# Layer 1 experts gathered tile by tile with tables turned between rounds; layer 2 queries turned inside the scan

## The chip, the cores and the metric

The kernel runs on the 8 cores of one Trainium2 chip. Every core runs the same program on its own 512 tokens of width 128. The metric is the device time in microseconds (us) of the slowest core. Each core has TensorE (PE, matmuls), VectorE (DVE), ScalarE (ACT), GpSimd (POOL) and SyncE (SP, which issues the DMAs here). Each engine works through its own list of instructions in order, and semaphores order the engines against each other.

## The reference, cut to what matters

Four layers, each with a mixer (half a) and a feed-forward part (half b). Two halves are touched.

```python
# layer 1, half b: two of eight experts for each token, 64 places per expert and group of 256 tokens
probs = softmax(xg @ w_router); _gate, idx = top_k(probs, 2)
priority = cumsum(expert_mask) * expert_mask - 1          # place of a token in its expert's queue
dispatch = one_hot(priority, 64); combine = probs[..., None] * dispatch
expert_in = einsum('gth,gtec->gech', xg, dispatch)
h = gelu(einsum('gech,ehf->gecf', expert_in, wi)); expert_out = einsum('gecf,efh->gech', h, wo)
out = einsum('gech,gtec->gth', expert_out, combine)

# layer 2, half a: attention (16 heads, 4 key heads, width 8) beside a selective scan of 128 states
q, k = rope(rms(x @ Wq, qn_w)), rope(rms(x @ Wk, kn_w))
attn_out = softmax(q @ k.T / sqrt(8)) @ v @ Wo
def step(h, (dt, bt, ct, xt)):                            # over the 512 tokens
    h = exp(dt * A) * h + dt * bt * xt; y = sum(h * ct)
x1 = x + 0.5 * attn_out + 0.5 * (y + x * Dp) @ Wout       # then a gated feed-forward part
```

## The kernel before

**Layer 1, half b** (`layer1_ffn`). NT = 4 tiles of 128 tokens, E = 8 experts. DVE makes `sent[:, j]` (line 1096), a 0/1 table of 128 tokens by 8 experts by 128 places, for j = 0 to 3. POOL makes `comb[:, j]` from it (line 1031), the same table weighted by `probs`; `comb` has two buffers. PE gathers each expert's rows (line 962): for each half of the experts, four float32 matmuls over the tiles into one PSUM bank. A 128x512 float32 matmul is recorded as two passes. Then PE turns the eight half tables of `comb` (line 974, four transposes each) and ACT copies each to `combT` (line 1013). Only after that does the loop over the experts begin: `wi` (line 982), gelu on ACT (line 1019), `wo` (line 991), the result copied by DVE (line 1100). At the end 32 matmuls of `combT` and `results` (line 998) give the output.

**Layer 2, half a** (`layer2_mixer`). DVE works through the front: projections, norms, `qk_norm` (line 1562), rope, splitting queries and keys in three bf16 parts, then the scan's inputs. PE turns 4 key heads and 16 query heads (line 1256, `identb` as the moving operand), through two banks that ACT (line 1412) and DVE (line 1639) copy out in turn. The scan covers 128 states as 64 pairs. For each pair POOL makes two input rows (line 1467) from a row of B that SP loads, broadcast to all partitions (`in_row`, line 1500); ACT makes two decay rows in PSUM (line 1423, a single buffer, so they wait for the scan of the pair before); DVE scans (line 1693, `scan`) and multiplies by the C row (line 1704, `read_out`). That C row is spread over the partitions by PE (line 1264, `spread_out`) from `grouped`, which SP fills with 12 small copies (line 1493). In the pairs named SHARED, POOL does the second product (line 1479) from `out_row` (line 1507). PE adds the products up (line 1329, `add`).

Attention's 64 score tiles are hung on the pairs by `steps`: one tile in even pairs, two in odd ones, from pair 0 on (`highest`, line 1645, is the DVE's share of a tile; `scores`, line 1273, the PE's, issued one tile ahead), and after the tiles two attention steps a pair. The orders on PE, DVE and ACT are written out by hand in this loop:

```python
for p, step in enumerate(steps):          # VectorE
    if step: highest(step[0])
    read_out(p)
    for t in step[1:]: highest(t)
    for t in step: attend(t)
    if p + 1 < PAIRS: scan(p + 1)
```

Of the kernel before, what the change touches and what calls it, by code (L numbers as in the profile page):

```python
# [889 lines left out]
def layer1_ffn(nc, m):  # L890
# [4 lines left out]
    with ExitStack() as ctx:  # L895
# [38 lines left out]
        with nc.Block() as block:  # L934
            @block.tensor
            def _(pe):
# [22 lines left out]
                for half in range(2):  # L959
                    for j in range(NT):  # L960
                        pe.wait_ge(sent_ready, j + 1)
                        ins = nc.tensor.matmul(bank[half][:, :], m.h[:, j, :], sent[:, j, 4 * half:4 * half + 4, :],
                                               start=(j == 0), stop=(j == NT - 1))
                    ins.then_inc(rows_made, 1)
                for j in range(NT):
                    pe.wait_ge(comb_ready, j + 1)
                    for half in range(2):
                        k = 2 * j + half
                        if j == 0:
                            pe.wait_ge(rows_ready, half + 1)  # L970
                        else:
                            pe.wait_ge(combT_ready, k - 1)
                        for e in range(4):
                            ins = nc.tensor.transpose(bank[half][:, e * P:(e + 1) * P], comb[:, j % 2, 4 * half + e, :],
                                                      m.ident[:, :])
                        ins.then_inc(comb_turned, 1)
# [25 lines left out]
            @block.scalar  # L1002
            def _(act):
                act_statistics(act, nc, m, L)
                act_copy_hT(act, nc, m, L, bank[7])
                act.wait_ge(shifted_ready, 1)
                nc.scalar.activation(probs[:, :, :], probs[:, :, :], ACT.Exp).then_inc(exps_ready, 1)
                for half in range(2):
                    act.wait_ge(rows_made, half + 1)
                    nc.scalar.activation(rows[:, 4 * half:4 * half + 4, :], bank[half][:, :], ACT.Copy).then_inc(rows_ready, 1)  # L1010
                for k in range(2 * NT):
                    act.wait_ge(comb_turned, k + 1)
                    nc.scalar.activation(combT[:, k // 2, 4 * (k % 2):4 * (k % 2) + 4, :], bank[k % 2][:, :], ACT.Copy)\
                        .then_inc(combT_ready, 1)
                for e in range(E):
                    act.wait_ge(hidden_made, e + 1)
                    if e >= 2:
                        act.wait_ge(expert_made, e - 1)
                    nc.scalar.activation(hidden[:, e % 2, :, :], bank[2 + e % 2][:, :], ACT.Gelu_apprx_tanh)\
                        .then_inc(hidden_ready, 1)  # L1020

            @block.gpsimd
            def _(pool):
                nc.gpsimd.tensor_copy(ones[:, :], m.ones[:, :])  # L1024
                nc.gpsimd.tensor_copy(upto[:, :], m.upto[:, :]).then_inc(constants_ready, 1)
                pool.wait_ge(probs_ready, 1)
                for j in range(NT):
                    pool.wait_ge(sent_ready, j + 1)
                    if j >= 2:
                        pool.wait_ge(comb_turned, 2 * (j - 1))  # L1030
                    nc.gpsimd.tensor_tensor(comb[:, j % 2, :, :], sent[:, j, :, :],
                                            bc(probs[:, j, :].unsqueeze(2), [P, E, P]), ALU.mult).then_inc(comb_ready, 1)

            @block.vector
            def _(dve):
# [62 lines left out]
                for e in range(E):  # L1098
                    dve.wait_ge(expert_made, e + 1)
                    nc.vector.tensor_copy(results[:, e, :], bank[4 + e % 2][:, 0:P]).then_inc(expert_ready, 1)  # L1100
# [4 lines left out]
def layer2_mixer(nc, m):  # L1105
# [24 lines left out]
    busy = len([step for step in steps if step and step[0] < TILES])  # L1130
# [8 lines left out]
    with ExitStack() as ctx:  # L1139
# [9 lines left out]
        part_copied = [L.counter(f"part_copied{i}") for i in range(2)]  # L1149
# [4 lines left out]
        scan_inputs, rows_split, rows_grouped = L.counter("scan_inputs"), L.counter("rows_split"), L.counter("rows_grouped")  # L1154
# [55 lines left out]
        value_bank = [m.bank[6 - g % 2] for g in range(KV)]  # L1210

# [13 lines left out]
        with nc.Block() as block:  # L1225
            @block.tensor
            def _(pe):
# [22 lines left out]
                pe.wait_ge(split_ready, 1)  # L1250
                for i in range(QK):
                    if i >= 2:
                        pe.wait_ge(part_copied[i % 2], i // 2)
                    for j in range(NT):
                        split = k_split[:, j * KV + i, :] if i < KV else q_split[:, j * H + i - KV, :]
                        ins = nc.tensor.matmul(bank[i % 2][0:USED, j * P:(j + 1) * P], split, identb[:, :], start=True, stop=True)
                    ins.then_inc(parts_turned, 1)
                for i in range(2):
                    pe.wait_ge(part_copied[i], QK // 2)
# [7 lines left out]
                def scores(t):  # L1267
                    if t >= TILES:
                        return
                    h, j = divmod(t, NT)  # L1270
                    if t:
                        pe.wait_ge(top_ready, t)
# [3 lines left out]
                def attend(t):  # L1276
                    u = t - LAG
                    if u + 1 >= 0 and (u + 1) % SET == 0 and (u + 1) // SET < KV:
                        g = (u + 1) // SET
                        pe.wait_ge(shift_ready, g + 1)  # L1280
                        if g >= 2:
# [31 lines left out]
                def spread_out(p):  # L1313
# [3 lines left out]
                    if p not in SHARED:  # L1317
                        pe.wait_ge(top_ready, TILES)
                    rows = out_rows(p)
# [13 lines left out]
                scores(0)  # L1333
                pe.wait_ge(rows_grouped, 16 * PARTS * N // GROUP)
                spread_out(0)
                for p, step in enumerate(steps):
                    if step:
                        scores(step[0] + 1)
# [6 lines left out]
                    if p:  # L1345
                        add(p - 1)
# [33 lines left out]
            def _(act):  # L1380
# [28 lines left out]
                for i in range(0, QK, 2):  # L1409
                    act.wait_ge(parts_turned, i + 1)  # L1410
                    turned = k_turned[0:USED, i, :] if i < KV else q_turned[0:USED, i - KV, :]
                    nc.scalar.activation(turned, bank[0][0:USED, :], ACT.Copy).then_inc(part_copied[0], 1)
                for i in range(2):
                    act.wait_ge(part_copied[i], QK // 2)
# [9 lines left out]

                decays(0)
# [59 lines left out]
            def _(sp):  # L1485
# [4 lines left out]
                sp.wait_ge(rows_split, 1)  # L1490
                for g in range(N // GROUP):
                    for k in range(PARTS):
                        sp.dma_start(grouped[k * GROUP:(k + 1) * GROUP, g, :], parts[g * GROUP:(g + 1) * GROUP, k, :])\
                            .then_inc(rows_grouped, 16)
# [16 lines left out]
            def _(dve):  # L1511
# [48 lines left out]
                for j in range(NT):  # L1560
                    for lo, hi, k in ((0, H, 0), (H, QK, 1)):
                        nc.vector.tensor_tensor(heads[:, j, lo:hi, :], heads[:, j, lo:hi, :],
                                                bc(w['qk_norm'][:, k * HD:(k + 1) * HD].unsqueeze(1), [P, hi - lo, HD]), ALU.mult)
# [72 lines left out]
                for i in range(1, QK, 2):  # L1636
                    dve.wait_ge(parts_turned, i + 1)
                    turned = k_turned[0:USED, i, :] if i < KV else q_turned[0:USED, i - KV, :]
                    nc.vector.tensor_copy(turned, bank[1][0:USED, :]).then_inc(part_copied[1], 1)
# [1042 lines left out]
```

## Time and profile before

| what | value |
|---|---|
| median of 3 runs | 960.1 us (959.1 to 961.19) |
| profiled execution | 957.04 us, span of its slowest core (core 3) 955.3 us |
| spans of the eight cores | 948.2 to 955.3 us |
| busy in the span, core 3 | DVE 671.5, PE 573.8, ACT 423.9, POOL 290.4 us |
| `scan` (L1693) | 84 instructions, 147.2 us, first at 314.0, last at 575.2 us |

The span runs from the first to the last instruction of a core; the device time holds 1.7 us more. Times in the rows below are microseconds from the span's start, all of core 3. A row of the timeline gives start, length, engine, line, operation, output and inputs, count, and in brackets how long the engine sat idle before it and what ended that. "x10" merges ten instructions in a row.

### The profile page before, as it was taken

The numbers are of one execution on the slowest core, as the hardware profiler recorded it, in microseconds if no ns is written. First come the engines' busy times: TensorE is split into PE (matmuls) and PEld (weight loads), VectorE is DVE, ScalarE is ACT, GpSimd is POOL, SyncE is SP. The second block draws the span as 40 slices with busy tenths as digits, with TensorE's granted clock in tenths as the row PEclk, the third lists the DMA queues.
The fourth block names the chain that finished last, engine by engine and source line by source line (L and its number), as shares of the span: only waits on it lengthen the run. The fifth ranks groups of instructions, "written<-read, shape, count | busy, mean of one in ns | idle before, by whom it ended". The sixth has DMA issues, their size and how long they took to land. (4 is left out here: it accounts for less than half of the span.)

```text
span 955.3 us, 10173 instructions; the slowest of 8 cores (948.2 to 955.3 us)
## 1 busy us (share of the span) xinstructions
PE 573.8 (60%) x2670; PEld 307.5 (32%) x2670; DVE 671.5 (70%) x1983; ACT 423.9 (44%) x1070; POOL 290.4 (30%) x289
## 2 busy tenths in 40 slices
PE   4499569648446577988888967688961000000475
PEld 2367543227424122322333323435641000000264
DVE  4721446360375899999998894586757999999655
ACT  3244147504224334544545542265634666666112
POOL 1000000021000998978988770110004222210100
PEclk9789869859865699999999998677875555555565
DMA  9400230000003998889886660000000000000100
GB/s 277 140 1 1 82 94 1 1 0 2 1 1 99 220 220 186 175 166 194 174 175 157 143 112 1 0 1 1 1 1 1 1 0 1 1 1 1 44 1 11
DMA packets 27218, 64.21 MB, mean 67 GB/s; under 512 B 3724, under 2 KB 6680, under 8 KB 27032
## 3 DMA queue, kind: packets, MB, share of 16 engines
q1 hardware_dynamic: 27160, 63.56, 29.2%
q8 instruction: 21, 0.34, 0.2%
q14 instruction: 37, 0.30, 0.1%
HBM read 62.37 MB, written 0.79 MB: 66 GB/s over the span
## 5 line engine op out<-in xcount | busy, mean ns | idle before, releaser
L1467 POOL TENSOR_TENSOR L_W<-l2a_in_row,l2a_uT 128x512 f32<-128x512 f32 x128 | 160.8, 1284 | 53.6 <-DMA l2a_in_row<-l2a_row_store 53.6
L1693 DVE TENSOR_TENSOR_SCAN L_W<-psum,L_W 128x1024 f32<-128x1024 f32 (+1 forms) x84 | 147.2, 1773 | 15.2 <-ACT psum L1423 13.8
L1329 PE MATMUL psum<-l2a_products,ident 128*128 128x512 f32 x256 | 130.8, 637 | 0.0
L2195 ACT ACTIVATE l3a_ring<-l3a_pre 128x32 f32<-128x32 f32 x512 | 106.0, 232 | 49.1 <-DVE l3a_pre L2244 48.6
L1423 ACT ACTIVATE psum<-l2a_deltaT,side_by_side 128x511 f32<-128x511 f32 x128 | 83.9, 683 | 96.6 <-DVE L_W L1693 96.5
L2244 DVE TENSOR_TENSOR_SCAN l3a_pre<-psum,l3a_ring 128x64 f32<-128x64 f32 x512 | 121.1, 278 | 4.7 <-POOL l3a_ring L2205 0.8
L2181 PE MATMUL psum<-turned,l3a_xr 128*128 128x128 f32 x8 | 2.1, 441 | 157.3 <-DVE l3a_xr L2256 157.3
L1479 POOL TENSOR_TENSOR l2a_products<-L_W,l2a_out_row 128x512 f32<-128x512 f32 x52 | 66.1, 1272 | 43.5 <-DVE L_W L1693 42.9
L2205 POOL TENSOR_TENSOR l3a_ring<-l3a_x_in,side_by_side 128x256 f32<-128x256 f32 x64 | 39.2, 625 | 89.4 <-DVE l3a_pre L2244 78.3
L1329 PEld LDWEIGHTS psum<-l2a_products,ident 128*128 128x128 f32 x256 | 50.6, 203 | 48.3 <-issue 43.2
L1024 POOL CAST l1b_ones<-ones 128x128 bf16<-128x128 f32 x1 | 0.3, 289 | 186.3 <-SPq L934 186.3
L1437 ACT ACTIVATE l2a_exps<-psum 128x512 f32<-128x512 f32 x64 | 38.2, 597 | 41.7 <-PE psum L1295 41.7
L2181 PEld LDWEIGHTS psum<-turned,l3a_xr 128*128 128x128 f32 x8 | 1.8, 327 | 158.0 <-DVE l3a_xr L2256 158.0
L2235 DVE SCALAR_TENSOR_TENSOR l3a_scrap<-l3a_ring,l3a_c_sum 128x64 f32<-128x64 f32 x256 | 51.4, 201 | 0.2 <-ACT l3a_ring L2195 0.2
L1704 DVE TENSOR_TENSOR l2a_products<-L_W,psum 128x512 f32<-128x512 f32 (+1 forms) x64 | 50.0, 781 | 1.0 <-DVE L_W L1693 0.4
L1273 PE MATMUL psum<-l2a_k_turned,l2a_q_turned 72*128 72x512 bf16 x64 | 26.3, 410 | 33.0 <-DVE l2a_top L1645 31.1
L1645 DVE TENSOR_REDUCE l2a_top<-psum 128x1 f32<-128x512 f32 x64 | 43.0, 672 | 2.6 <-PE psum L1273 2.5
L244 PE MATMUL psum<-ident,h 128*128 128x128 f32 x28 | 7.7, 430 | 55.3 <-DVE h L230 55.3
L648 DVE SCALAR_TENSOR_TENSOR l0b_y<-psum,l0b_gates,l0b_y 128x128 f32<-128x128 f32 x32 | 9.0, 345 | 44.2 <-PE psum L561 44.2
L1264 PE MATMUL psum<-l2a_grouped,l2a_three_hot 96*128 96x512 bf16 x76 | 28.5, 401 | 15.5 <-DVE l2a_products L1704 15.5
L817 ACT ACTIVATE l1a_weights<-psum 128x512 f32<-128x512 f32 x64 | 33.7, 601 | 8.5 <-PE psum L771 8.4
L599 ACT ACTIVATE l0b_hidden<-psum,cols 128x512 f32<-128x512 f32 x32 | 22.0, 687 | 30.6 <-PE psum L570 30.0
(549 smaller groups left out, 1204.2 us busy)
## 6 DMA issues: line engine op xcount, KB each, us to landing
l2a_in_row<-l2a_row_store SPq DMA_DIRECT2D x64, 512.0 KB, 6.0
l2a_out_row<-l2a_row_store SPq DMA_DIRECT2D x52, 256.0 KB, 6.2
side_by_side<-in_side_by_side_dram SPq DMA_DIRECT2D x1, 2321.0 KB
L_W<-in_L_ffn_W_dram SPq DMA_DIRECT2D x1, 2048.0 KB
L_W<-in_L_ffn_wi_dram SPq DMA_DIRECT2D x1, 2048.0 KB, 8.9
l0a_wmod<-in_L_wmod_dram SPq DMA_DIRECT2D x4, 384.0 KB, 7.9
l3b_mask<-_ffn_attention_mask_dram SPq DMA_DIRECT2D x1, 1024.0 KB, 6.5
turned<-in_turned_dram SPq DMA_DIRECT2D x1, 512.0 KB, 6.6
```

Of the source, the lines that this page charges most:

```text
L1329: ins = nc.tensor.matmul(total[:, :], m.ident[:, :], products[:, p % SUMMED, i, :], start=(p == 0 and i == 0), stop=(p == PAIRS - 1 and i ...
L1423: nc.scalar.activation(decay[:, i, 1:T], deltaT[:, 1:T], ACT.Exp, scale=w['L2_A'][:, n:n + 1]).then_inc(decay_ready, 1)
L1437: nc.scalar.activation(exps[:, u % SLOTS, :], shifted_bank[:, :], ACT.Exp, scale=float(HD ** -0.5))\
L1467: nc.gpsimd.tensor_tensor(inputs[:, n % INPUTS, :], in_row[:, p % LOADS_IN, n % 2, :], uT[:, :], ALU.mult)\
L1479: nc.gpsimd.tensor_tensor(products[:, p % SUMMED, 1, :], state[p % STATES][:, 1, :], out_row[:, k % ROWS_OUT, :], ALU.mult).then_inc(pool_ ...
L1645: nc.vector.reduce_max(top[:, j, h:h + 1], score_bank[:, :], axis=AX.X).then_inc(top_ready, 1)
L1693: nc.vector.tensor_tensor_scan(state[p % STATES][:, rows, :].rearrange(both), decay[:, rows, :].rearrange(both), inputs[:, at + rows.start ...
L1704: nc.vector.tensor_tensor(products[:, p % SUMMED, rows, :], state[p % STATES][:, rows, :], out_rows(p), ALU.mult).then_inc(read, 1)
L2195: nc.scalar.activation(ring[:, (t + 1) % RING, own, 0], pre[:, own, 1], ACT.Tanh).then_inc(step_done[c], 1)
L2205: nc.gpsimd.tensor_tensor(ring[:, t % RING:t % RING + BATCH, :, 1], bc(x_in[:, t:t + BATCH].unsqueeze(2), [P, BATCH, S]), bc(w['L3_Bm'][:, ...
L2235: nc.vector.scalar_tensor_tensor(out=scrap[:, t % 2, :], in0=ring[:, (t + 1) % RING, :, 0], scalar=1.0, in1=c_sum[:, :], op0=ALU.mult, op1 ...
L2244: nc.vector.tensor_tensor_scan(pre[:, own, :].rearrange(flat), decay[:, own, :].rearrange(flat), ring[:, t % RING, own, :].rearrange(flat) ...
```

## The change

In layer 1 the gathering loop is turned round (tiles outside, halves inside), POOL waits for all four `sent` tables before it weights the first, the eight turned tables move in between the rounds of the expert loop, and DVE copies them instead of ACT.

In layer 2 the front turns only the 4 keys, each into a bank of its own (5, 6, 7, 2), and DVE copies them once the scan's inputs are made. Queries are turned in the scan: four ahead of pair 0, two in each of the pairs 1 to 6, all copied by ACT. The first two pairs carry no score tile (`FIRST`), so that every tile sits two pairs later; SHARED has 53 pairs instead of 52. SP issues the first four `in_row` loads ahead of the 12 `grouped` copies, and PE waits for each group of these by itself. `qk_norm` becomes two instructions instead of eight.

```diff
 # layer1_ffn, PE
-                for half in range(2):
-                    for j in range(NT):
-                        pe.wait_ge(sent_ready, j + 1)
+                for j in range(NT):
+                    pe.wait_ge(sent_ready, j + 1)
+                    for half in range(2):
                         ins = nc.tensor.matmul(bank[half][:, :], m.h[:, j, :], sent[:, j, 4 * half:4 * half + 4, :],
...
+                def turn_table(k):
+                    pe.wait_ge(comb_ready, k // 2 + 1)
+                    if k >= 2:
+                        pe.wait_ge(combT_ready, k - 1)
+                    for e in range(4):
+                        ins = nc.tensor.transpose(bank[k % 2][:, e * P:(e + 1) * P], comb[:, k // 2 % 2, 4 * (k % 2) + e, :],
...
                 for e in range(E + 1):
                     if e < E:
+                        if e % 4 == 0:
+                            pe.wait_ge(rows_ready, e // 4 + 1)
...
+                    if e == 0:
+                        pe.wait_ge(rows_ready, 2)
+                    if e < 2 * NT:
+                        turn_table(e)
 # POOL
-                for j in range(NT):
-                    pool.wait_ge(sent_ready, j + 1)
+                pool.wait_ge(sent_ready, NT)
+                for j in range(NT):
 # DVE, in the expert loop; the same copy leaves ACT
+                    if e < 2 * NT:
+                        dve.wait_ge(comb_turned, e + 1)
+                        nc.vector.tensor_copy(combT[:, e // 2, 4 * (e % 2):4 * (e % 2) + 4, :], bank[e % 2][:, :])\
+                            .then_inc(combT_ready, 1)
 # layer2_mixer
+    FIRST = 2
-        n = 1 + p % 2 if t < TILES else 2
+        n = 0 if p < FIRST else 1 + p % 2 if t < TILES else 2
+    def turned_in(p):
+        begin = 0 if p == 0 else KV + 2 * (p - 1)
+        return range(min(KV + begin, QK), min(KV + (KV if p == 0 else begin + 2), QK))
 # PE, front
                 pe.wait_ge(split_ready, 1)
+                pe.wait_ge(abs_ready, 1)
+                pe.wait_ge(gates_ready, 2)
+                for i in range(KV):
+                    turn(i)
+                pe.wait_ge(keys_copied, KV)
                 pe.wait_ge(scan_inputs, 1)
 # PE, scan
-                scores(0)
-                pe.wait_ge(rows_grouped, 16 * PARTS * N // GROUP)
+                turn_queries(0)
                 spread_out(0)
                 for p, step in enumerate(steps):
                     if step:
+                        if step[0] == 0:
+                            scores(0)
                         scores(step[0] + 1)
...
                     if p:
+                        turn_queries(p)
                         add(p - 1)
 # ACT
                 decays(0)
+                copy_queries(0)
                 for p, step in enumerate(steps):
                     if p + 1 < PAIRS:
                         decays(p + 1)
+                    if p:
+                        copy_queries(p)
 # SP: this block stood ahead of the loop, with one counter for all groups
+                    if i == LOADS_IN - 1:
+                        sp.wait_ge(rows_split, 1)
+                        for g in range(N // GROUP):
+                            for k in range(PARTS):
+                                sp.dma_start(grouped[k * GROUP:(k + 1) * GROUP, g, :], parts[g * GROUP:(g + 1) * GROUP, k, :])\
+                                    .then_inc(rows_grouped[g], 16)
 # DVE
-                for j in range(NT):
-                    for lo, hi, k in ((0, H, 0), (H, QK, 1)):
-                        nc.vector.tensor_tensor(heads[:, j, lo:hi, :], heads[:, j, lo:hi, :],
+                for lo, hi, k in ((0, H, 0), (H, QK, 1)):
+                    nc.vector.tensor_tensor(heads[:, :, lo:hi, :], heads[:, :, lo:hi, :],
...
-                for i in range(1, QK, 2):
+                for i in range(KV):
                     dve.wait_ge(parts_turned, i + 1)
...
```

## Rows read from the trace of the kernel before

**Rows 1.** Expert stage by stretch: PE, PEld, DVE, ACT, POOL busy; clock; DMA share, GB/s.
```profile
206.40:210.30 3.90, 3.78 (x4) 1.12 (x4) 3.90 (x4) 0.00 (x0) 3.74 (x2) 0.52 0.00 0
210.30:213.20 2.90, 1.12 (x2) 0.30 (x2) 2.90 (x2) 0.00 (x0) 1.83 (x1) 1.00 0.00 0
213.20:217.00 3.80, 3.74 (x5) 1.65 (x6) 0.01 (x1) 0.60 (x1) 0.00 (x0) 0.55 0.00 0
219.40:225.70 6.30, 4.40 (x33) 3.32 (x32) 0.00 (x0) 4.12 (x8) 3.75 (x2) 1.00 0.01 3
```
**Rows 2.** Timeline of the expert stage.
```profile
205.18 8.03 DVE L1096 TENSOR_TENSOR l1b_sent<-count_up,l1b_place 128x1024 f32<-128x1024 f32 x4
206.56 5.57 POOL L1031 TENSOR_TENSOR l1b_comb<-l1b_sent,l1b_probs 128x1024 f32<-128x1024 f32 x2 [16.52 <-DVE l1b_sent L1096]
213.26 6.26 PE L962 MATMUL psum<-l1b_sent,h 128*128 128x512 f32 x10 [1.71 <-DVE l1b_sent L1096]
221.01 3.75 POOL L1031 TENSOR_TENSOR l1b_comb<-l1b_sent,l1b_probs 128x1024 f32<-128x1024 f32 x2 [8.88 <-PE psum L974]
224.81 1.09 PE L974 MATMUL psum<-ident,l1b_comb 128*128 128x128 f32 x8 [0.76 <-POOL l1b_comb L1031]
226.61 1.28 ACT L1019 ACT_TABLE_LOAD   x1
227.91 1.09 ACT L1019 ACTIVATE l1b_hidden<-psum 128x512 f32<-128x512 f32 x2
241.42 0.29 DVE L1100 COPY l1b_results<-psum 128x128 f32<-128x128 f32 x1 [0.66 <-PE psum L991]
```
**Rows 3.** Line 1096 by itself: duration in ns, min/median/max.
```profile
L1096 DVE TENSOR_TENSOR l1b_sent<-count_up,l1b_place x4: 1220/2068/2919, 205.2 to 210.3; 128x1024 f32<-128x1024 f32 x4
```
**Rows 4.** Timeline of the mixer's front and first pairs.
```profile
275.55 1.30 DVE L1562 TENSOR_TENSOR l2a_qkv<-l2a_qkv,repeated 128x128 f32<-128x128 f32 x8
293.38 0.69 DVE L1624 TENSOR_TENSOR L_W<-L_W,l2a_parts 128x512 f32<-128x512 f32 x1 [0.73 <-DMA l2a_row_store<-L_W]
295.90 7.39 SPq L1493 DMA_DIRECT2D l2a_grouped<-l2a_parts  x12
296.73 0.69 DVE L1632 TENSOR_TENSOR l2a_uT<-l2a_deltaT,l2a_xnT 128x512 f32<-128x512 f32 x1
297.54 0.69 DVE L1639 CAST l2a_k_turned<-psum 72x512 bf16<-72x512 f32 x1
303.33 2.28 SPq L1500 DMA_DIRECT2D l2a_in_row<-l2a_row_store  x4
309.74 7.41 POOL L1467 TENSOR_TENSOR L_W<-l2a_in_row,l2a_uT 128x512 f32<-128x512 f32 x6 [53.60 <-DMA l2a_in_row<-l2a_row_store]
312.58 1.30 ACT L1423 ACTIVATE psum<-l2a_deltaT,side_by_side 128x511 f32<-128x511 f32 x2
314.01 2.29 DVE L1693 TENSOR_TENSOR_SCAN L_W<-psum,L_W 128x1024 f32<-128x1024 f32 x1 [3.00 <-ACT psum L1423]
317.60 1.26 POOL L1479 TENSOR_TENSOR l2a_products<-L_W,l2a_out_row 128x512 f32<-128x512 f32 x1 [0.45 <-DMA l2a_out_row<-l2a_row_store]
317.76 2.29 DVE L1693 TENSOR_TENSOR_SCAN L_W<-psum,L_W 128x1024 f32<-128x1024 f32 x1 [0.29 <-ACT psum L1423]
```
**Rows 5.** From issue to landing, all transfers of the tile `l2a_out_row`.
```profile
DMA to landing us min/median/max: 4.0/6.2/11.8
```
**Rows 6.** The same for the tile `l2a_grouped`.
```profile
DMA to landing us min/median/max: 1.8/1.9/1.9
```
**Rows 7.** A stretch of the front's turning, columns as in rows 1.
```profile
303.30:309.70 6.40, 4.63 (x36) 3.46 (x35) 3.36 (x5) 2.75 (x5) 0.00 (x0) 0.50 0.83 213
```
**Rows 8.** Timeline: the first `add` matmuls of the scan.
```profile
322.49 3.62 PE L1329 MATMUL psum<-l2a_products,ident 128*128 128x512 f32 x4
```
**Rows 9.** Timeline: VectorE in the last two pairs.
```profile
570.61 2.33 DVE L1693 TENSOR_TENSOR_SCAN L_W<-psum,L_W 128x512 f32<-128x512 f32 x2
576.47 0.69 DVE L1704 TENSOR_TENSOR l2a_products<-L_W,psum 128x512 f32<-128x512 f32 x1
```

More of the change, by code:

```diff
@@ L1129, in layer2_mixer @@
     assert t >= ITERATIONS
-    busy = len([step for step in steps if step and step[0] < TILES])
+    busy = 1 + max(p for p, step in enumerate(steps) if step and step[0] < TILES)
+    def turned_in(p):
+        begin = 0 if p == 0 else KV + 2 * (p - 1)
+        return range(min(KV + begin, QK), min(KV + (KV if p == 0 else begin + 2), QK))
     SHARED = [p for p in range(PAIRS) if p < busy or p % 5 in (1, 3)]
@@ L1148, in layer2_mixer @@
         split_ready, parts_turned = L.counter("split_ready"), L.counter("parts_turned")
-        part_copied = [L.counter(f"part_copied{i}") for i in range(2)]
+        keys_copied, query_copied = L.counter("keys_copied"), L.counter("query_copied")
         in_made, sel_ready, sel_used = L.counter("in_made"), L.counter("sel_ready"), L.counter("sel_used")
@@ L1153, in layer2_mixer @@
         abs_ready, log_ready = L.counter("abs_ready"), L.counter("log_ready")
-        scan_inputs, rows_split, rows_grouped = L.counter("scan_inputs"), L.counter("rows_split"), L.counter("rows_grouped")
+        scan_inputs, rows_split = L.counter("scan_inputs"), L.counter("rows_split")
+        rows_grouped = [L.counter(f"rows_grouped{g}") for g in range(N // GROUP)]
         scores_made, top_ready, shifted_made, exps_ready = (L.counter(n) for n in
@@ L1248, in _, with turn @@
                 nc.tensor.matmul(bank[5][:, :], w['L2_Wg'][:, :], xnT[:, :], start=True, stop=True).then_inc(gates_made, 1)
[L1250 to L1253, printed above, removed]
+                def turn(i):
+                    to = key_bank[i] if i < KV else query_bank[i % 2]
                     for j in range(NT):
                         split = k_split[:, j * KV + i, :] if i < KV else q_split[:, j * H + i - KV, :]
-                        ins = nc.tensor.matmul(bank[i % 2][0:USED, j * P:(j + 1) * P], split, identb[:, :], start=True, stop=True)
+                        ins = nc.tensor.matmul(to[0:USED, j * P:(j + 1) * P], split, identb[:, :], start=True, stop=True)
                     ins.then_inc(parts_turned, 1)
-                for i in range(2):
-                    pe.wait_ge(part_copied[i], QK // 2)
+                pe.wait_ge(split_ready, 1)
+                pe.wait_ge(abs_ready, 1)
[3 more added lines that the diff above has]
+                pe.wait_ge(keys_copied, KV)
                 pe.wait_ge(scan_inputs, 1)
@@ L1331, in add, with turn_queries @@
                     ins.then_inc(summed, 1)
-                scores(0)
-                pe.wait_ge(rows_grouped, 16 * PARTS * N // GROUP)
+                def turn_queries(p):
+                    for i in turned_in(p):
+                        if i >= KV + 2:
+                            pe.wait_ge(query_copied, i - KV - 1)
+                        turn(i)
+                turn_queries(0)
                 spread_out(0)
@@ L1408, in _ @@
                 nc.scalar.activation(softplus[:, :], softplus[:, :], ACT.Ln, bias=1.0).then_inc(log_ready, 1)
[L1409 to L1414, printed above, removed]
+                act.wait_ge(scan_inputs, 1)
                 nc.scalar.activation(decay[:, :, 0], m.ones[:, 0:2], ACT.Copy, scale=0.0)
@@ L1423, in decays, with copy_queries @@
                         nc.scalar.activation(decay[:, i, 1:T], deltaT[:, 1:T], ACT.Exp, scale=w['L2_A'][:, n:n + 1]).then_inc(decay_ready, 1)
+                def copy_queries(p):
+                    for i in turned_in(p):
+                        act.wait_ge(parts_turned, i + 1)
+                        nc.scalar.activation(q_turned[0:USED, i - KV, :], query_bank[i % 2][0:USED, :], ACT.Copy)\
+                            .then_inc(query_copied, 1)
                 decays(0)
+                copy_queries(0)
                 for p, step in enumerate(steps):
@@ L1634, in _ @@
                 dve.sem_inc(scan_inputs, 1)
-                for i in range(1, QK, 2):
+                for i in range(KV):
                     dve.wait_ge(parts_turned, i + 1)
-                    turned = k_turned[0:USED, i, :] if i < KV else q_turned[0:USED, i - KV, :]
-                    nc.vector.tensor_copy(turned, bank[1][0:USED, :]).then_inc(part_copied[1], 1)
+                    nc.vector.tensor_copy(k_turned[0:USED, i, :], key_bank[i][0:USED, :]).then_inc(keys_copied, 1)
                 def highest(t):
```

42 lines of the change are left out of this document (17 added, 25 removed).

## Prediction, written before the result

> **What bounds the kernel now.** I read four views, in this order. The table of busy time says that no engine is busy for the whole span, so the stages have to be read one by one. The stretches of the expert stage [rows 1] show who works when: the reader is to see that PE gathers at the lower clock level in two pieces (granted 0.52, then 0.55, about 1.2 GHz), with the higher level (2.4 GHz) between them and after them, and that from 219.4 to 225.7 us four engines pass the eight tables round while no expert is computed. The timeline of that stage [rows 2] gives the chain: `sent` on DVE to 213.21, gathering on PE to 219.52, tables to 225.9, a table load on ACT, gelu from 227.91, the last expert at 241.42. The timeline of the mixer [rows 4] shows a front that is one chain on DVE to 297.4 (`uT`), after which nothing that the scan needs is done on DVE, yet the scan begins only at 314.01. Two things hold it. POOL's input rows begin at 309.74, released by the first `in_row` load, which SP issued at 303.33 because 12 small copies of 0.6 us each stood ahead of it [rows 4]. The decay rows on ACT begin at 312.58, behind the turning of 16 queries. From 314 to 577 us DVE is the bound, pair by pair, so that what is won at the scan's first pairs is kept unless a pair stalls.
>
> **Experts: gathering.** The first `sent` took 1220 ns, the longest 2919 [rows 3], and POOL's weighting stood beside the long ones from 206.56 [rows 2]. With POOL held back until all four are made, four times 1.22 end at about 210.0 instead of 213.21. PE then has 16 passes without a gap from 206.4. What a pass costs follows from the ten that ended the gathering: 3.74 us of them at the lower level and 2.52 at the higher [rows 1, 2]; with a high pass at half a low one, that is 0.88 and 0.44. Before, the clock rose 3.9 us after PE began, and fell again when PE stood waiting for a tile [rows 1]. Without the wait I take one rise at 210.3: 4.4 passes until then, 11.6 after, end at 215.4 instead of 219.5. If no rise came the end would be 220.5; if it came at once, 213.5.
>
> **Experts: the loop.** ACT copies the two halves of the rows as PE finishes them (two activations of this size took 1.09 [rows 2]), the second at 216.0. The table load of 1.28, which before followed the last table copy at 226.61, follows here, and the first gelu starts at 217.3 instead of 227.91: 10.6 earlier. PE still has the same `wi` and `wo` matmuls behind it, without gaps, plus seven of the eight tables (the first is turned while ACT works). Two tables took 1.09 [rows 2], tail included; I take 0.5 each, so 3.5 more. Sum: 7.1 earlier. The bounds are 0.43 and 0.55 a table, 6.7 to 7.6. What else the loop takes in is hidden: DVE's copy of 0.69 (price of the cast of the same size in [rows 4]) beside a round of some 2.3 us in which DVE did one copy of 0.29 [rows 2]; POOL's weighting, 1.9 a tile [rows 2], two tiles before the loop and one every second round. Without that cover a table costs up to 0.7 more a round, 5 in all. With the gathering's bounds the stage gives 2 to 9.
>
> **Front.** `qk_norm` took 1.30 [rows 4] in eight instructions. Two do the same elements: 512 for the queries, for which a product of that size is 0.69 (line 1632 in [rows 4]), and 128 for the keys, at most 0.3. It saves 0.3 to 0.6; I take 0.4, as DVE is the chain here. PE's new waits (`abs_ready`, `gates_ready`) cost nothing: DVE wants the turned keys only after `uT`, at 297.4. Then DVE copies four keys, 0.6 to 0.7 each, to 300.0; ACT's table load and two decays (1.28 and 1.30 [rows 2, 4]) run beside it to 300.2, and four queries, two on the way at a time, to 303.2.
>
> **First pairs.** The stores of the rows had landed at 293.35, where line 1624 went on [rows 4]. SP issues `in_row` there, ten us earlier. Before, 6.4 us lay between issue and POOL's start; so POOL begins at 299.8, two input rows of 1.24 make 302.3, and the scan of pair 0 runs from 302.3 to 304.6, against 314.01. Now its `read_out` needs `grouped`, and behind that wait on DVE stands the scan of pair 1. The copies are issued from 295.9 as before, but on SP's queue they are behind 2 MB of `in_row`. Such a transfer was seen before: the `out_row` load behind the four took 11.8 us where the median is 6.2 [rows 5], landing at 317.5 [rows 4], and the fourth `in_row` must have landed about 2.5 before it (256 KB at the 213 GB/s of [rows 7] is 1.2, plus issue), at 315, 11.7 after the first issue. So the first three copies land at about 305.6 instead of 1.9 us after issue [rows 6]; PE spreads (0.6), and the product runs at 306.2. A stall of 1.6. The bounds are nothing, if the copies pass, and 4, if they also wait for each other in the queue. The Trainium skill (DMA: Bandwidth & Descriptors, Queues, rings and completion order) says that each DMA engine takes the descriptors of a ring in order, and that a later write may still finish sooner. That speaks against moving the copies back; the row agrees that a late transfer waits, and by the second half of the rule the sum would come out 1.6 better.
>
> Pair 1 scans at 306.9, pair 2 at 310.6 (a pair without a tile costs a scan of 2.29 and ACT's 1.30 with handover, 3.75, the same as pair 0 before with one tile: its scan waited 0.29 for ACT [rows 4]). So a pair without a tile saves nothing against one with a single tile. Then a second stall: PE issues `scores(0)` only in pair 2, behind two turned queries and `add(0)`. PE stood at granted 0.50 in all of the turning, though busy for 4.63 of 6.4 us [rows 7], and the first adds took 3.62 [rows 8]. From the product of pair 1 at 309.9: spread 0.6, two queries 0.9, add 3.4, scores 0.6, so `highest(0)` starts at 315.4 where the scan ended at 312.9. A stall of 2.5, bounds 0.5 (clock risen) and 3. Pair 3, which carries what pair 1 carried before, scans at 316.4 against 317.76: 1.35 earlier.
>
> From there the pairs repeat those of before, two places later, and the last two are no longer needed: 6.55 us from 570.61 to the end of the product at 577.16 [rows 9]. Turned queries in pairs 2 to 6 cost ACT two copies a pair (1.2), which still fit behind the decays; I take 0.5 in all, bounds 0 and 6 (each of four pairs held 1.5 by a late add). The mixer's sum: 1.35 + 6.55 - 0.5 = 7.4, and 0.4 in front.
>
> **Sum.** 7.1 + 0.4 + 7.4 = 14.9 off 957.04 for the profiled execution. That one was 3.1 below the median of the runs, 960.1; against the median I predict 945.2.
>
> **Rivals.** *A: the first pairs stall longer* (copies at 308 or later, the clock low through pair 6). For it: the granted 0.50 in [rows 7]. Against it: ACT and PE have room in these pairs. Cost 3 to 6 more: 948 to 951. *B: the copies pass the loads and the clock rises early in the scan*: 1.6 and 2 better, 941.6. For it [rows 6], against it [rows 5]. *C: the expert stage wins little*, because the clock rises late or the tables hold the rounds: 2 to 3 instead of 7, so 950. Against it: granted 1.00 while the tables were turned, at 4.40 us busy of 6.3 [rows 1]. *D, on the other side: slower, because PE stays at the lower level from the gathering through the loop.* Between the first gelu's end, 228.5, and 241.4 PE ran 14 groups of four matmuls, 0.92 each [rows 2]. At half the clock the gathering ends at 220.5, two `wi` groups and a table pass by 225.3, and 14 groups of 1.85 and seven tables of 1.0 put the last expert at 258; the output, 32 matmuls or eight such groups, takes another 7.4. Lost 24, won 7.8 in the mixer and its front: 976. It decides once it holds for a third of that time, where the 7.8 are gone. For it: the clock fell within the 1.7 us that PE waited before 213.26 [rows 1, 2]. Against: the new order has no such wait. *E: the change does not move the end*, since the scan is held by POOL or the loads: 957 to 961; POOL idled behind DVE's scans and the loads never held it after the first, so little speaks for it.
>
> **How the numbers follow.** Forecast (942.5 to 947.5) 0.5, A 0.2, B 0.12, C 0.08, E 0.04, D 0.06. The range that leaves out D, E and the far ends of A and B is 940.5 to 951.5. No change means within 0.2%, 1.9 us, about what measurements of this kernel can tell. Faster 0.90, same 0.04, slower 0.06.
>
> **What would show it.** Right: `sent` at four times 1.2 and one rise of the clock in the gathering; first gelu near 217, last result near 234; first scan near 295 (302.3 less the 7.5 won ahead of it); idle time of DVE before the first product, ended by the spreading; idle before the first `highest`; the scan's end 15 earlier. Wrong: rounds of the loop longer than 2.5, gelu waiting, pairs above 4.2 us after pair 4, or POOL waiting for `in_row`.

## The result, and the profile of the changed kernel

| | before | changed | ratio |
|---|---|---|---|
| median, us | 959.67 (959.1 to 961.19, 4 runs) | 947.77 (946.08 to 951.86, 4 runs) | 0.988 [0.9843, 0.9916] |
| profiled execution, us | 957.04 | 946.08 (span 944.4, core 2) | |

The change saves 11.9 us of the predicted 14.9. The time lies inside the range, 2.6 above the forecast and 0.3 above the forecast's own range. Executions in which one die of the chip ran at a lower granted clock (two of e2's ten, one of e6's four, two of e8's four, one of e10's five) are left out of the figures below.

The cores reach a stage up to 6 us apart, so I split the time by stretches that each core begins and ends itself, and take the mean of eight cores:

| stretch | before | changed | difference | predicted |
|---|---|---|---|---|
| first `sent` to the first use of the experts' output | 43.5 | 36.6 | -6.9 | -7.1 |
| from there to `uT` | 47.4 | 46.8 | -0.7 | -0.4 |
| `uT` to the first scan | 17.3 | 4.4 | -12.9 | -11.7 |
| first scan to the end of the last product | 263.3 | 271.7 | +8.4 | +4.3 |
| sum | | | -12.0 | -14.9 |

The first two stretches came out near their terms. The third won 1.2 more than predicted and the last lost 4.1 more, and these two make the miss.

**Expert stage.** Timeline of the changed kernel, core 2 (columns as in [rows 2]):

```profile
210.21 4.63 DVE L1097 TENSOR_TENSOR l1b_sent<-count_up,l1b_place 128x1024 f32<-128x1024 f32 x4
211.49 9.73 PE L962 MATMUL psum<-l1b_sent,h 128*128 128x512 f32 x16 [3.73 <-DVE l1b_sent L1097]
215.00 3.75 POOL L1032 TENSOR_TENSOR l1b_comb<-l1b_sent,l1b_probs 128x1024 f32<-128x1024 f32 x2 [19.93 <-DVE l1b_sent L1097]
220.40 0.60 ACT L1015 ACTIVATE l1b_rows<-psum 128x512 f32<-128x512 f32 x1 [16.66 <-PE psum L962]
...
221.88 1.28 ACT L1020 ACT_TABLE_LOAD   x1
...
225.02 0.29 DVE L1102 COPY l1b_results<-psum 128x128 f32<-128x128 f32 x1 [1.64 <-PE psum L992]
225.45 0.69 DVE L1105 COPY l1b_combT<-psum 128x512 f32<-128x512 f32 x1
227.24 0.29 DVE L1102 COPY l1b_results<-psum 128x128 f32<-128x128 f32 x1 [1.09 <-PE psum L992]
...
239.69 0.29 DVE L1102 COPY l1b_results<-psum 128x128 f32<-128x128 f32 x1 [0.20 <-PE psum L992]
```

Busy time by windows, same core (columns as in [rows 1]):

```profile
211.40:216.70 5.30, 5.21 (x6) 2.19 (x7) 3.44 (x4) 0.00 (x0) 1.70 (x1) 0.50 0.00 0
216.70:220.50 3.80, 3.80 (x10) 1.71 (x9) 0.00 (x0) 0.10 (x1) 2.05 (x2) 0.99 0.00 0
220.50:240.00 19.50, 18.87 (x162) 17.94 (x160) 7.87 (x16) 7.06 (x11) 3.79 (x2) 1.00 0.01 2
...
305.00:312.50 7.50, 5.11 (x14) 2.31 (x14) 2.29 (x1) 2.94 (x5) 4.72 (x4) 0.51 0.99 242
312.50:318.00 5.50, 4.03 (x18) 1.49 (x16) 5.22 (x7) 2.38 (x4) 5.50 (x6) 1.00 1.03 273
```

The reader is to see `sent` at 1.16 us each once POOL stands still, the gathering in one piece with one rise of the clock, and rounds of 2.22 us in which DVE's table copy (0.69) hides. On this core the clock rose 5.2 us after PE began, against 3.9 in the prediction; over the cores the gathering took 9.1 us, and 9.0 was predicted.

**First pairs.** Timeline, same core, in order of time:

```profile
290.77 1.75 SPq L1531 DMA_DIRECT2D l2a_in_row<-l2a_row_store  x4
293.37 8.59 SPq L1537 DMA_DIRECT2D l2a_grouped<-l2a_parts  x12
294.19 0.69 DVE L1669 TENSOR_TENSOR l2a_uT<-l2a_deltaT,l2a_xnT 128x512 f32<-128x512 f32 x1
295.00 7.39 POOL L1503 TENSOR_TENSOR L_W<-l2a_in_row,l2a_uT 128x512 f32<-128x512 f32 x6 [40.94 <-DVEq L1670]
...
297.85 2.29 DVE L1730 TENSOR_TENSOR_SCAN L_W<-psum,L_W 128x1024 f32<-128x1024 f32 x1 [0.37 <-ACT psum L1450]
...
301.22 0.69 DVE L1741 TENSOR_TENSOR l2a_products<-L_W,psum 128x512 f32<-128x512 f32 x1 [1.07 <-PE psum L1282]
301.94 2.29 DVE L1730 TENSOR_TENSOR_SCAN L_W<-psum,L_W 128x1024 f32<-128x1024 f32 x1
302.01 1.98 SPq L1544 DMA_DIRECT2D l2a_out_row<-l2a_row_store  x1
305.69 2.29 DVE L1730 TENSOR_TENSOR_SCAN L_W<-psum,L_W 128x1024 f32<-128x1024 f32 x1 [0.74 <-ACT psum L1450]
307.44 1.26 POOL L1515 TENSOR_TENSOR l2a_products<-L_W,l2a_out_row 128x512 f32<-128x512 f32 x1 [5.05 <-DMA l2a_out_row<-l2a_row_store]
308.85 3.68 PE L1353 MATMUL psum<-l2a_products,ident 128*128 128x512 f32 x4 [2.38 <-POOL l2a_products L1515]
312.78 0.69 DVE L1682 TENSOR_REDUCE l2a_top<-psum 128x1 f32<-128x512 f32 x1 [4.80 <-PE psum L1293]
313.99 2.28 DVE L1730 TENSOR_TENSOR_SCAN L_W<-psum,L_W 128x1024 f32<-128x1024 f32 x1
```

On this core and two others POOL now waits for `uT`: it starts 0.8 us after the instruction that makes `uT` starts. On the other five cores it still waits for the first `in_row`, which the prediction named as a sign of being wrong, and starts 1.2 to 3.4 us after that instruction. Core 6, timeline:

```profile
292.56 3.74 POOL L1503 TENSOR_TENSOR L_W<-l2a_in_row,l2a_uT 128x512 f32<-128x512 f32 x3 [43.50 <-DMA l2a_in_row<-l2a_row_store]
```

The stall ahead of the first product ends with the copies: the third of them landed 5.8 to 8.8 us after its issue (1.8 to 1.9 in the kernel before), and on every core PE spread the row within 0.1 us of that landing.

The second stall is the news: SP took 8.59 us to issue the 12 copies, so the first `out_row` went out only at 302.01; POOL's first product waited 5.05 us for it, `add(0)` waited for that product and ran at the lower clock level, and the first score stood behind `add(0)` on PE. Over the cores DVE waited 2.15 us ahead of the first product (1.07 to 3.47) and 3.6 ahead of the first `highest` (1.72 to 5.24).

**Later pairs.** After every 16th tile VectorE splits the finished maxima into three bf16 parts: one sign change, three casts and two subtractions of 128x16. One such split, timeline of the changed kernel, core 2:

```profile
491.56 0.68 DVE L1741 TENSOR_TENSOR l2a_products<-L_W,psum 128x512 f32<-128x512 f32 x1
492.34 0.17 DVE L1691 TENSOR_SCALAR l2a_top<-l2a_top 128x16 f32<-128x16 f32 x1
492.38 4.96 POOL L1503 TENSOR_TENSOR L_W<-l2a_in_row,l2a_uT 128x512 f32<-128x512 f32 x4
492.58 1.14 DVE L1695 CAST l2a_shift<-l2a_top 128x16 bf16<-128x16 f32 x1
493.80 1.14 DVE L1698 TENSOR_TENSOR l2a_top<-l2a_top,l2a_shift 128x16 f32<-128x16 f32 x1
495.01 1.17 DVE L1695 CAST l2a_shift<-l2a_top 128x16 bf16<-128x16 f32 x1
496.25 1.13 DVE L1698 TENSOR_TENSOR l2a_top<-l2a_top,l2a_shift 128x16 f32<-128x16 f32 x1
497.46 0.20 DVE L1695 CAST l2a_shift<-l2a_top 128x16 bf16<-128x16 f32 x1
```

The same cast lasts 0.20 with POOL idle and 1.14 beside one of POOL's products (1.24). Lined up pair by pair with the kernel before, most pairs have the same length to 0.1 us, but this one, pair 44, took 9.2 us on every core against 7.3 of pair 42 before. Rows of that split in the kernel before, core 3:

```profile
495.72 2.53 POOL L1467 TENSOR_TENSOR L_W<-l2a_in_row,l2a_uT 128x512 f32<-128x512 f32 x2
495.92 1.15 DVE L1658 CAST l2a_shift<-l2a_top 128x16 bf16<-128x16 f32 x1
497.15 1.15 DVE L1661 TENSOR_TENSOR l2a_top<-l2a_top,l2a_shift 128x16 f32<-128x16 f32 x1
498.37 0.20 DVE L1658 CAST l2a_shift<-l2a_top 128x16 bf16<-128x16 f32 x1
501.79 1.27 POOL L1479 TENSOR_TENSOR l2a_products<-L_W,l2a_out_row 128x512 f32<-128x512 f32 x1 [3.54 <-DVE L_W L1693]
```

There POOL makes two input rows and then waits for the scan whose second product it does; here it makes four in a row, and two more of VectorE's operations fall beside them. The list SHARED accounts for it: after the last pair with a score tile it holds only pairs whose number leaves 1 or 3 when divided by 5. Pair 43, next after the split before, is in it; pair 45, next after the split now, is not, so POOL has no product to wait for. This is read from the code and these rows; no run here changes the list by itself.

The small operations sum to 11.9 us a core before and 14.1 after (mean of the cores); 1.9 of the 2.2 between them lie in this last split (5.0 for 3.1) and 0.35 in the first (3.7 for 3.4). With every one at its shortest (0.174, 0.202 and 0.184 us) the 24 would take 4.6.

### The profile page after: what moved, and what is told of

It is laid out like the page before. It is cut to its first block and busy times, and to the rows that moved or that the text cites. A ratio compares the mean times of both kernels' runs of the same rounds, so it can differ in the third digit from the quotient of the medians.

```text
span 944.4 us, 10189 instructions; the slowest of 8 cores (936.6 to 944.4 us)
## 1 busy us (share of the span) xinstructions
PE 561.4 (59%) x2669; PEld 301.1 (32%) x2669; DVE 671.9 (71%) x1977; ACT 421.8 (45%) x1068; POOL 288.8 (31%) x290
## 5 line engine op out<-in xcount | busy, mean ns | idle before, releaser
L1730 DVE TENSOR_TENSOR_SCAN L_W<-psum,L_W 128x1024 f32<-128x1024 f32 (+1 forms) x82 | 147.2, 1813 | 12.6 <-ACT psum L1450 11.3
```

The costliest lines, as they stand in the source:

```text
L1730: nc.vector.tensor_tensor_scan(state[p % STATES][:, rows, :].rearrange(both), decay[:, rows, :].rearrange(both), inputs[:, at + rows.start ...
```

## The experiments

Each kernel stands beside runs of the kernel before on the same chip: 960.1 us beside e1 to e4, 957.3 beside e5 to e8, 955.4 beside e9 to e11; the first two rows are the pair of the result. So ratios can be compared between these groups, medians only within one. The columns on scans and small operations are means of the eight cores in the profiled execution.

| kernel | median, us | ratio to before | first to fourth scan | first to last scan | split on VectorE |
|---|---|---|---|---|---|
| before | 959.67 | | | 261.3 | 11.9 |
| changed | 947.77 | 0.988 [0.9843, 0.9916] | 15.9 | 269.8 | 14.1 |
| e1 experts only | 952.36 | 0.9916 [0.9899, 0.9934] | | 261.1 | 11.8 |
| e2 mixer only | 955.1 | 0.9948 [0.9934, 0.9961] | | 271.5 | 14.2 |
| e3 one group first | 946.63 | 0.9861 [0.9837, 0.9885] | 13.9 | 267.0 | 13.8 |
| e4 score ahead of add | 947.46 | 0.9868 [0.9852, 0.9884] | 13.3 | 269.9 | 16.4 |
| e5 split on POOL | 928.88 | 0.9704 [0.9688, 0.972] | 16.0 | 250.9 | none |
| e6 e3 and e4 | 943.6 | 0.9858 [0.984, 0.9876] | 12.3 | 266.8 | 14.5 |
| e7 group from ScalarE | 945.84 | 0.9878 [0.9857, 0.9898] | 13.7 | 267.4 | 14.1 |
| e8 fill ahead of gathering | 945.26, 947.12 | none given | | 269.6 | 14.3 |
| e9 before, split on POOL | 938.88 | 0.9835 [0.9816, 0.9855] | | 244.6 | none |
| e10 e5, e6 and e8 | 923.3 | 0.9668 [0.9649, 0.9687] | 11.8 | 246.6 | none |
| e11 one tile-free pair | 945.74 | 0.9907 [0.9871, 0.9943] | 13.6 | 266.9 | 16.0 |

**e1 and e2: each half alone.** e1 has the changed `layer1_ffn` in the kernel before; e2 the old one in the changed kernel.

> Layer 1 as changed, layer 2 as before. If the two halves add up, this alone wins what the expert stage won in the trace of the changed kernel (from the first sent to the output matmuls 29.8 us against 36.6, so 6.8): about 953. Rival: the stage's gain is eaten by a later start of something in layer 2 (weights, clock), then under 3 and about 958.

> Layer 1 as before, layer 2 as changed. From the scan's inputs to the last product the changed kernel took 275.8 us against 280.4, and the front 0.4 less: 5.0 won, about 955. If the first pairs were worth what was predicted (7.8), 952. Rival: the gain of the mixer came from the experts' earlier end only by accident of phase, then 958 or more.

0.84% (8.1 us) and 0.52% (5.0 us) add up to 1.36%, against 1.2% for both: within the intervals the halves add up. e1's stage took 36.6 us from `sent`, as in the changed kernel; what fell short is the mixer, 5.0 of its 7.8.

**e3: one group of copies ahead of the first `out_row`.** Groups 1 to 3 follow later.

```diff
                     if i == LOADS_IN - 1:
                         sp.wait_ge(rows_split, 1)
-                        for g in range(N // GROUP):
-                            for k in range(PARTS):
+                    if i in GROUP_AT:                     # {3: 0, 8: 1, 11: 2, 14: 3}
+                        g = GROUP_AT[i]
+                        for k in range(PARTS):
```

> The changed kernel with only the first three of the twelve grouped copies ahead of the first out_row load; the others go between later loads. Theory: the second stall (VectorE idle 4.8 us before the first highest) comes from the out_row load of pair 0, which stands behind nine copies that nobody needs yet on SyncE's queue; GpSimd's product, then add(0), then scores(0) follow it. Expected: that load issued some 6 us earlier, the idle 2.4 us or less, time 2.4 lower, about 945.4. Rival: the stall is the slow add(0) at the lower clock alone; then the idle stays 4 to 5 us and the time does not move.

SP's queue in e3's timeline, core 2:

```profile
293.32 1.84 SPq L1540 DMA_DIRECT2D l2a_grouped<-l2a_parts  x3
295.21 0.58 SPq L1547 DMA_DIRECT2D l2a_out_row<-l2a_row_store  x1
...
312.31 0.69 DVE L1685 TENSOR_REDUCE l2a_top<-psum 128x1 f32<-128x512 f32 x1 [2.35 <-PE psum L1295]
```

The load is issued 6.8 us earlier in the span, and the wait ahead of the first `highest` falls from 3.6 to 2.1 over the cores, 2.35 on this one against 4.80. So 1.5 us of it was the late `out_row`. First to last scan falls by 2.8; in the device time the intervals overlap.

**e4: the first score ahead of the first add** (PE's order in pair 1).

```diff
                     if step:
-                        if step[0] == 0:
-                            scores(0)
                         scores(step[0] + 1)
...
                     if p:
                         turn_queries(p)
+                        if p == FIRST - 1:
+                            scores(0)
                         add(p - 1)
```

> The changed kernel with scores(0) issued ahead of add(0) on TensorE. Theory: the first tile waits only for its place behind add(0); ahead of it the idle before the first highest is nothing, and as scores(1) is now behind add(0), some 1.3 us come back one tile later: 3.5 won, about 944.3. Rival: the first tile is late for its query or its bank; then the idle stays.

The wait ahead of the first `highest` is gone on all cores, the fourth scan comes 2.6 us earlier, and yet first to last scan is unchanged. The split in pair 12 shows where it went (timeline, core 5; the POOL rows are listed ahead):

```profile
345.71 2.60 POOL L1503 TENSOR_TENSOR L_W<-l2a_in_row,l2a_uT 128x512 f32<-128x512 f32 x2
348.19 1.34 POOL L1515 TENSOR_TENSOR l2a_products<-L_W,l2a_out_row 128x512 f32<-128x512 f32 x1
349.41 2.56 POOL L1503 TENSOR_TENSOR L_W<-l2a_in_row,l2a_uT 128x512 f32<-128x512 f32 x2
...
346.27 5.73 DVE L1691 TENSOR_SCALAR l2a_top<-l2a_top 128x16 f32<-128x16 f32 x1
352.07 0.20 DVE L1695 CAST l2a_shift<-l2a_top 128x16 bf16<-128x16 f32 x1
```

The sign change of 128x16 lasted until POOL's run of five products ended at 351.97. That pair took 10.9 us, against 7.3 in the changed kernel on this core (10.3 against 8.0 over the cores); the other three splits kept their lengths.

**e5: the split on POOL.** The casts and subtractions move to POOL's list, behind the inputs that it makes in the same pair; the sign goes into `own_rows` on ScalarE, so five operations are left of six.

```diff
 # POOL, in the loop over pairs
+                    for t in [t for t in steps[p] if t < TILES and t % SET == SET - 1]:
...
+                        pool.wait_ge(top_ready, t + 1)
+                        for i in range(PARTS):
...
+                            nc.gpsimd.tensor_copy(part, rest)
...
+                            if i < PARTS - 1:
+                                nc.gpsimd.tensor_tensor(rest, rest, part, ALU.subtract)
...
```

> As the changed kernel, but the split of a finished group of heads into three bf16 parts (the 128x16 operations, six after every 16th tile) runs on POOL instead of VectorE; the sign change in front of it is put into the headmask copy. Theory (the head start of the scan is partly given back where VectorE's small operations last 1.13 to 1.17 us instead of 0.2 beside a GpSimd operation): the pairs that hold a split fall from 7.3 to 9.2 us towards the 3.75 to 3.99 us of the others, the first to the last scan from a mean of 269.8 us to 256 to 264, the time to about 935 to 943 us. Rival (the small operations are not what those pairs wait for, or POOL, five operations later in these pairs, becomes the bound): first to last scan within 2 us of 269.8, time 945 to 950.

The theory held, and by more than it expected. Instructions by line in e5, core 5 (busy us, mean ns):

```profile
L1526 POOL CAST l2a_shift<-l2a_top 128x16 bf16<-128x16 f32 x12 | 3.1, 257 | 1.1
L1529 POOL TENSOR_TENSOR l2a_top<-l2a_top,l2a_shift 128x16 f32<-128x16 f32 x8 | 1.8, 228 | 1.1
```

The 20 operations take 4.9 us on POOL, none of them longer than 0.38 on any core, and the pairs with a split take 3.74, 4.04, 3.99 and 3.74 us, like their neighbours.

**e6: e3 and e4 together.**

> The changed kernel with both earlier edits at the first pairs: one group of copies ahead of the first result row instead of four, and the first score before the first add. Theory (two separate waits, each removed by its own edit, the rest of the gain lost in the later pairs): no idle time ahead of the first highest, first to fourth scan below the 13.3 and 13.9 us of the two apart, about 12.5; but the time of 945 to 947 us as with one of them. Rival (the two gains add through to the end): first to last scan below 266, time about 944.

First to fourth scan is 12.3, as expected, and first to last no shorter than in e3 alone: the second 1.6 us of the front did not arrive. The time is the rival's, but the kernel before took 957.3 beside it, and the ratio is that of e3.

**e7: that group's copies issued by ScalarE.**

```diff
+                act.wait_ge(rows_split, 1)
+                for k in range(PARTS):
+                    act.dma_start(grouped[k * GROUP:(k + 1) * GROUP, 0, :], parts[0:GROUP, k, :]).then_inc(rows_grouped[0], 16)
                 act.wait_ge(scan_inputs, 1)
```

> As the run with one group ahead of the first result row, but the three copies of that group are issued by ScalarE, which idles there, so that the first result row's DMA is the first thing behind in_row on SyncE's queue. Theory (the wait ahead of the first product is the landing of the copies themselves, 1.8 us from issue, wherever they are issued from): the wait of 1.1 to 3.5 us ahead of the first product stays within 0.5 us of that run, time 946 to 947. Rival (it is the issue order of SyncE's queue behind in_row): that wait falls by 1 us or more, time about 945.5.

The wait ahead of the first product is 1.8 us over the cores, 1.6 in e3: the rival falls, the order of SyncE's queue is not what this wait is. The reason given in the theory falls too: from ScalarE's queue the third copy landed 7.7 to 9.1 us after its issue, not 1.8. The copies are late beside the `in_row` loads whichever of the two queues they are on; why, no run here shows.

**e8: two fill groups on TensorE ahead of the gathering** (`pe_fill`, whose results nobody reads).

```diff
                 ins.then_inc(counted, 1)
+                pe_fill(nc, m, bank[2], 2)
                 for j in range(NT):
```

> The changed kernel with two extra fill matmul groups on TensorE ahead of layer 1's gathering, whose results nobody reads. Theory (the gathering's first 5.2 us run at the granted clock of 0.50 because TensorE did little before it, so that work put ahead of it moves the rise forward): the clock rises in the gathering's first 2 us, the gathering falls from 9.7 us to 6 to 8, sent to output from 29.8 us to about 28, time 945.5 to 946.5. Rival (the gathering waits for the transposed tables or for VectorE's and ScalarE's copies, not for TensorE's clock): sent to output within 0.3 us of 29.8, time unchanged at 947 to 948.

Windows of e8, core 3: the fill, then the gathering:

```profile
208.49:212.36 3.87, 3.76 (x10) 1.15 (x7) 3.08 (x13) 0.00 (x0) 0.00 (x0) 0.50 0.00 0
212.36:216.00 3.64, 3.64 (x7) 1.65 (x8) 3.35 (x3) 0.00 (x0) 0.13 (x1) 0.74 0.00 0
216.00:220.50 4.50, 4.50 (x13) 1.93 (x12) 0.00 (x0) 0.63 (x2) 3.62 (x2) 1.00 0.00 0
```

With PE busy for 3.76 us ahead of it, the gathering took 7.5 us over the cores instead of 9.1, and the stage 35.1 instead of 36.6. The device time, from two executions, doesn't settle a gain of this size.

**e9: the kernel before with e5's edit.**

> The kernel before, with the split of the finished groups of heads moved from VectorE to POOL and nothing else changed. Theory (the change shifts where VectorE's small operations meet POOL's products and so gives back some 3 us of its head start; without splits on VectorE the change is worth its whole predicted sum): first to last scan falls from 261.4 to 244.5 to 246.5 us, time 943 to 945.5, so that the changed kernel with the same edit stands 14 to 16 us below it. Rival (the missing 3 us are lost in the first pairs, and the split costs the kernel before as much as the changed one): first to last scan 242.5, time 940 to 941.5, the difference 12 us as between the two unedited kernels.

By the records the theory holds for that stretch: first to last scan 244.6, and with the splits off VectorE the change lengthens it by 6.2 us instead of 8.4. From `uT` to the last product the change then wins 6.1 us instead of 4.4, only 1.6 more, as the first scan of e5 began 0.6 later after `uT` than that of the changed kernel. By the device time it is not settled: 938.88 is below both expectations, and the ratio of e5 to e9, 0.9704/0.9835 = 0.987, is some 12.6 us, with the intervals' ends between 9 and 16. In e9 the layers after the last scan also took 2.5 us less (mean of the cores). Some 1.2 of it come from cores 2 and 3 of the kernel before, which took 378 us from the last product to the end where its other six took 372 to 374; the rest stays open.

**e10: e5, e6 and e8 together.**

> The changed kernel with the split on POOL, one group of copies ahead of the first result row, the first score ahead of the first add, and the two fill groups ahead of layer 1's gathering. Theory (these are separate losses, and with no split on VectorE what is won in the first pairs reaches the end): first to last scan 250.9 less 3 to 7 us, so 244 to 248, time 921 to 926. Rival (the later pairs have another limit, so that the first pairs' gain is lost again): first to last scan 250 to 251, time 926.5 to 928, from the gathering's clock alone.

The theory held: 923.3 us, and first to last scan 4.3 us below e5. What e6 couldn't bring to the end arrives once the splits are off VectorE. This is the best version of the study, 3.3% under the kernel before.

**e11: one tile-free pair** (`FIRST = 1`).

> The changed kernel with one tile-free pair ahead of the first score instead of two. Theory (the second stall is the wait for the first result row and the adds at low clock, behind which the first score stands; with one tile-free pair the score is asked for one pair, 3.75 us, earlier and waits longer): first score's wait 6 to 9 us, first to last scan within 2 us of 269.8, time 946 to 950. Rival (the tile-free pairs themselves cost the end a pair each): first to last scan near 266, time about 944.

My theory misread the order: with one tile-free pair the first score stands ahead of `add(0)` on PE, so its wait was nothing instead of 6 to 9 us. First to last scan came out as the rival said (266.9), the split grew as in e4 (16.0), the last one took 5.0 us as in the changed kernel (the pair after it, 44, is not in SHARED either), and the device time can't be told from the changed kernel's.

## Why the prediction was right or wrong

**Right.** Gathering, loop and rounds: 6.9 measured for 7.1, and e1 alone gave 0.84%. Pairs without a tile at 3.75 us: two scans in the changed kernel stand 3.75 apart (301.94 and 305.69). The stall ahead of the first product, released by the spreading behind late copies: 2.15 us for 1.6, inside its bounds. Only its reason was in part wrong: the prediction had the copies late because they stood behind the loads on SP's queue, and in e7 they were as late on ScalarE's.

**The step that failed: "From there the pairs repeat those of before, two places later."** They repeat except, above all, where VectorE splits. The small operations were drawn out by 2.2 us more (14.1 for 11.9), 1.9 of it in pair 44, where POOL now makes four input rows in a row because pair 45 is not in SHARED. The first split depends on the front as well: 3.7 us in the changed kernel, 6.0 in e4 and 5.3 in e11, but 3.4 in e3. e5 shows that the cost disappears when the operations move, and e9, by the records, that the change then loses 2.2 less from the first to the last scan. From the fourth scan on the change is 2.9 us longer in all than the kernel before from its second; the 0.7 beyond the splits are near the 0.5 set down for the turned queries, but they do not lie where queries are turned: pairs 4 to 6 kept their lengths.

**Mis-sized.** The second stall: 2.5 predicted, 3.6 over the cores. I named the turned queries and `add(0)` at the lower clock, which is right, but not the `out_row` load that I had myself moved behind 12 copies; e3 puts 1.5 us on it. With the first stall and what follows the fourth scan came 15.9 us after the first, not 14.1: 1.8. Against it, POOL's start was put too late, 3.1 us after the start of `uT` where it came 1.7 after (mean of the cores; on three cores `in_row` had landed before `uT` was made), and the scan began 1.2 earlier than predicted. The mixer's account: 7.4, with the 0.5 for queries taken off, + 1.2 - 1.8 - 2.2 = 4.6, and 4.4 was measured.

**Rivals.** Rival A's place was right and its price too high: the first pairs did stall longer, but only by 1.8. B's copies did not pass the loads and its clock came no earlier. C's stage won 6.9, not 2 to 3, and E's unmoved end did not come. D's half clock never showed in the loop (granted 0.99 and 1.00 from 216.7 on); the sign given for it was misread, as [rows 1] have the higher level until 213.2, so that it fell at the end of PE's wait or after it.

## What to carry to other kernels

A stage that is bound by one engine doesn't repeat itself when it is shifted against another engine: look for short operations whose recorded length is several times their shortest, and count how many meet the neighbour in the new order. A choice tied to a step's number, as SHARED is here, has to be looked at again when the work moves to other numbers. When loads are reordered in a queue, follow every later load of that queue, not only the ones named in the change. A gain at the front of a chain is worth measuring at its end, as e4 shows.

## What the runs showed of the hardware that I had not expected

VectorE's casts and subtractions of 128x16, 0.18 to 0.20 us alone, took 1.12 to 1.22 beside POOL's products of 1.24, and a sign change of that size, 0.17 at its shortest, up to 5.73 beside five of them in a row, while its reductions from PSUM (0.67) and products with a PSUM operand (0.68) kept their length. The Trainium skill (SBUF — State Buffer, Who interferes with whom) says that VectorE and GpSimd share one pair of ports, that casts and scalar operations in their two-port modes and operations with two SBUF inputs contend for it, that the loser waits for the whole instruction, and that reductions never contend. The trace agrees, by 1.14 us for one product; that a waiting operation sat through five of them is longer than one instruction, and no run here shows why.

SyncE's issue rate is a cost of its own: 12 copies took 8.59 us (7.39 in [rows 4]), and the load behind them 1.98 us instead of 0.32 a little later in the same queue (core 2).

The same 32 KB copies that land 1.8 to 1.9 us after issue took 5.8 to 8.8 beside 2 MB of loads on the same queue, and 7.7 to 9.1 from another engine's queue.
